# All rows in one place, a table of row scales, and z transposed by VectorE in the dense stage of every layer

### Which function is being tuned?

```python
# _L0_gnn_ref: three layers (L = 3), n = 50000 rows, D = 128, 12500 edges sorted by dst
h = x
h_list = [x]
for l in range(3):
    msg = relu(h[src] + edge_attr)
    agg = segment_sum(msg, dst, num_segments=n)
    z = (1.0 + eps[l]) * h + agg
    u = z @ W1[l] + b1[l]                       # 128 -> 256
    u = gamma[l] * (u - u.mean(0)) * rsqrt(u.var(0) + 1e-5) + beta[l]
    u = relu(u)
    h = relu(u @ W2[l] + b2[l])                 # 256 -> 128
    h_list.append(h)
y = concatenate(h_list, axis=1) @ lin_w + lin_b # 512 -> 128

x = layernorm(x + y)
g = x @ W.T
x = layernorm(x + g + segment_sum(g[src], dst, num_segments=n))
```

### Which lines change?

All rows live in one DRAM tensor: h1 and h2 are now names for z_rows. The dense stages of layers 0 and 1 store the unscaled h there once, and the scaled copy z_new with its store is gone. The puts of layers 1 and 2 go over rows of h, after every reader of h in that layer has landed. A table in DRAM holds one factor for each row: 1 + eps at first, and GpSimd puts 1.0 at each dst with 98 indirect transfers of one element a row for each of two layers. SyncE loads the table late in the dense stage before, in two layouts, by eight pieces of five transfers, and VectorE multiplies z by it in layers 1 and 2. By by_blocks, which is true in all three layers, every z is loaded in blocks by four transfers with runs of 128 bytes and transposed by VectorE; the TensorE transposes (L1066) and ScalarE copies of z are no longer issued.

```diff
+def by_blocks(n):
+
+    return 0 <= n < GROUPS * LAYERS
+
+
+def blocks_through(n):
+    return sum(by_blocks(m) for m in range(n + 1))
+
+
+def plain_through(n):
+    return n + 1 - blocks_through(n)
+
+
+def z_landed(n):
+
+    return sum(64 if by_blocks(m) else 16 for m in range(n % ZS, n + 1, ZS))
...
+PLACES = [0, 14, 28, 2 * (PAIRS - PAIR_0), 54, 68, 82, 96, GROUPS]
+PIECES = len(PLACES) - 1
+
+
+def piece_step(k):
+
+    return max(64 + 4 * k, PLACES[k + 1] + 2)
...
-    H = [None, rows_dram("h1_rows"), rows_dram("h2_rows")]
     HT = [None, rows_dram("h1_cols"), rows_dram("h2_cols")]
+
     Z = rows_dram("z_rows")
+    H = [None, Z, Z]
     Y0 = rows_dram("y0_rows")
+
+    U = [None] + [nc.dram_tensor(f"scale{l}", [GROUPS * GROUP, 1], F32).ap() for l in (1, 2)]
...
+        scale_b = sb("scale_b", [P, GROUPS, 16])
+        scale_r = sb("scale_r", [P, GROUPS, R])
...
-            def store_z(l, g):
-
-                k = g % 2
-                sp.wait_ge(z_new_up, l * GROUPS + g + 1)
-                sp.dma_start(Z[ORDER[g]].rearrange("p (r d) -> p r d", r=R), z_new[k][:, :, :]).then_inc(z_stored[k], 16)
+            def fill_scales():
+                sp.wait_ge(scale_up, 2)
+                sp.dma_start(U[1].rearrange("(p n) o -> p (n o)", p=P), scale_r[:, :, :].rearrange("p g r -> p (g r)")).then_inc(scale_fill, 16)
+                sp.dma_start(U[2].rearrange("(p n) o -> p (n o)", p=P),
+                             scale_b[:, :, :].rearrange("p g j -> p (g j)")[:, 0:GROUPS * R]).then_inc(scale_fill, 16)
+
+            def load_scales(l, k):
+
+                lo, hi = ORDER[PLACES[k]], ORDER[PLACES[k + 1] - 1] + 1
+                if k == 0:
+                    sp.wait_ge(scale_put, 16 * TILES * l)
+                if l > 1:
+                    sp.wait_ge(z_scaled, GROUPS * (l - 2) + PLACES[k + 1])
+                with nc.allow_non_contiguous_dma("a scale for each row"):
+                    for b in range(4):
+                        sp.dma_start(scale_b[32 * b:32 * (b + 1), lo:hi, :],
+                                     U[l].rearrange("(g c j) o -> c g (j o)", c=32, j=16)[:, lo:hi, :]).then_inc(scale_in, 16)
+                    sp.dma_start(scale_r[:, lo:hi, :],
+                                 U[l].rearrange("(g p r) o -> p g (r o)", p=P, r=R)[:, lo:hi, :]).then_inc(scale_in, 16)
...
@@ -354,17 +401,14 @@
                         need = sp.value_load(put_need[0:1, k, g // 2:g // 2 + 1], min_val=16 * CT, max_val=8 * CT * CHUNKS)
                         sp.wait_ge(put_done[k], need + 8 * CT * CHUNKS * l)
                         plain(sp)
-                if l == LAYERS - 1:
-                    if g >= ZS:
-                        sp.wait_ge(block_T, g - ZS + 1)
-                    else:
-                        sp.wait_ge(z_T, n - ZS + 1)
+                if n >= ZS:
+                    sp.wait_ge(z_T, plain_through(n - ZS))
+                    sp.wait_ge(block_T, blocks_through(n - ZS))
+                if by_blocks(n):
                     for b in range(4):
                         sp.dma_start(z[q][32 * b:32 * (b + 1), :].rearrange("c (b a) -> c b a", a=32),
                                      Z_blocks[ORDER[g], b].rearrange("(c b) a -> c b a", c=32)).then_inc(z_in[q], 16)
                 else:
-                    if n >= ZS:
-                        sp.wait_ge(z_T, n - ZS + 1)
                     sp.dma_start(z[q][:, :], Z[ORDER[g]]).then_inc(z_in[q], 16)
...
@@ -458,7 +504,9 @@
                             store_hT(l, i - 2)
                         if 0 <= i - 3 < GROUPS:
                             store_h(l, i - 3)
-                            store_z(l + 1, i - 3)
+                        for k in range(PIECES):
+                            if i == piece_step(k):
+                                load_scales(l + 1, k)
...
+                stored, layers = (row_stored, l - 1) if l < LAYERS else (z_stored, 0)
                 for t in range(c * CT, (c + 1) * CT):
                     by_tile = c in DST_ORDER[-2:]
                     if l and (by_tile or t == c * CT):
                         last = t if by_tile else (c + 1) * CT - 1
                         need = pool.value_load(reach[0:1, last:last + 1], min_val=16, max_val=16 * PAIRS)
                         for kk in range(2):
-                            pool.wait_ge(z_stored[kk], need + 16 * PAIRS * (l - 1))
+                            pool.wait_ge(stored[kk], need + 16 * PAIRS * layers)
...
+            def put_scales(l):
+                pool.wait_ge(scale_fill, 32)
+                for t in range(TILES):
+                    pool.indirect_dma_start(U[l], bass.IndirectOffsetOnAxis(put_i[:, t:t + 1], 0), ones[:, 0:1], None,
+                                            bounds_check=NODES - 1, oob_is_err=False).then_inc(scale_put, 16)
...
                 else:
+
+                    for q in range(XS):
+                        pool.wait_ge(x_in[q], 16 * len(range(q, (l + 1) * GROUPS, XS)))
+                    for k in range(RING):
+                        pool.wait_ge(src_in[k], 16 * sum(SIZES[m % NSC] for m in range(k, (l + 1) * NSC, RING)))
                     for k in range(2):
-                        pool.wait_ge(z_stored[k], 16 * PAIRS * l)
+                        pool.wait_ge(dst_in[k], 8 * TILES * (l + 1))
                 for c in PUT_ORDER:
                     put_rows(l, c)
+                if l < LAYERS - 1:
+                    put_scales(l + 1)
                 for c in DST_ORDER:
                     gather_dst(l + 1, c)
...
+            def start_scales():
+                dve.tensor_copy(scale_r[:, :, :], self_w[:, 1:2].unsqueeze(2).to_broadcast([P, GROUPS, R])).then_inc(scale_up, 1)
+                dve.tensor_copy(scale_b[:, :, :], self_w[:, 2:3].unsqueeze(2).to_broadcast([P, GROUPS, 16])).then_inc(scale_up, 1)
...
-                if l == 0:
-                    dve.scalar_tensor_tensor(hd[:, t, :], hd[:, t, :], self_w[:, 0:1], tot[n % TS][:, :], ALU.mult, ALU.add).then_inc(z_row_up, 1)
-                else:
-                    dve.tensor_tensor(hd[:, t, :], hd[:, t, :], tot[n % TS][:, :], ALU.add).then_inc(z_row_up, 1)
+                dve.scalar_tensor_tensor(hd[:, t, :], hd[:, t, :], self_w[:, l:l + 1], tot[n % TS][:, :], ALU.mult, ALU.add).then_inc(z_row_up, 1)
...
+            def scale_z(n):
+
+                l, g = divmod(n, GROUPS)
+                if g == 0:
+                    dve.wait_ge(scale_in, 80 * PIECES * l)
+                dve.wait_ge(z_in[n % ZS], z_landed(n))
+                if by_blocks(n):
+                    rows, scale = z[n % ZS][:, :].rearrange("p (j a) -> p j a", a=32), scale_b[:, ORDER[g], :]
+                else:
+                    rows, scale = z[n % ZS][:, :].rearrange("p (r d) -> p r d", d=D), scale_r[:, ORDER[g], :]
+                dve.tensor_tensor(rows, rows, scale.unsqueeze(2).to_broadcast(list(rows.shape)), ALU.mult).then_inc(z_scaled, 1)
+
+            def transpose_blocks(n):
+
+                dve.wait_ge(z_in[n % ZS], z_landed(n))
+                if n >= GROUPS:
+                    dve.wait_ge(z_scaled, n - GROUPS + 1)
+                dve.wait_ge(u_up, 2 * max(n - 1, 0))
+                dve.transpose(zT[n % 2][:, :].rearrange("p (l c h) -> p h l c", l=4, c=32), z[n % ZS][:, :]).then_inc(block_T, 1)
...
-                dve.wait_ge(z_stored[k], 16 * (PAIRS * l + g // 2))
-                dve.tensor_scalar(z_new[k][:, :, :], psR[:, :].rearrange("p (r d) -> p r d", d=D), self_w[:, l + 1:l + 2], None,
-                                  ALU.mult).then_inc(z_new_up, 1)
...
                     if l == 0 and s == TILES // 2:
                         order_tables()
+                        start_scales()
                     if l == 0 and s == TILES // 4:
                         centre_weights()
                     if s == TILES + 3:
                         sum_h(l)
                 assert batch_norm(l) == BN_STEPS
                 if l < LAYERS - 1:
+                    n = l * GROUPS
+                    for g in range(4):
+                        if l:
+                            scale_z(n + g)
+                        if by_blocks(n + g):
+                            transpose_blocks(n + g)
                     for g in range(GROUPS):
+                        if l and g + 4 < GROUPS:
+                            scale_z(n + g + 4)
                         copy_h(l, g)
+                        if g + 4 < GROUPS and by_blocks(n + g + 4):
+                            transpose_blocks(n + g + 4)
                 else:
                     for g in range(4):
-                        transpose_blocks(g)
+                        scale_z(l * GROUPS + g)
+                        transpose_blocks(l * GROUPS + g)
                     for i in range(GROUPS + 1):
                         if i + 4 < GROUPS:
-                            transpose_blocks(i + 4)
+                            scale_z(l * GROUPS + i + 4)
                         if i >= 1:
```

(50 more changed lines are left out.)

### What does the profiler show before the change?

How to read it: one execution, slowest core, us unless ns; L and a number is a source line. 1 busy time by engine, 2 the same in 40 slices (tenths; PEclk the granted TensorE clock), 3 DMA queues, 4 the chain that set the end, 5 groups by cost and what they waited for, 6 DMA issues and landing times.

```text
span 2446.6 us, 46059 instructions
## 1 busy us (share of the span) xinstructions
PE 2254.2 (92%) x12779; PEld 1639.0 (67%) x12779; DVE 1295.2 (53%) x4790; ACT 1261.2 (52%) x3025; POOL 1198.2 (49%) x1195
## 2 busy tenths in 40 slices
PE   6989979999998898999999899799999999978884
PEld 6989945555555885555555689566666666668873
DVE  5777733333332663333333267466666666669985
ACT  2344436666663444666666344233333333358884
POOL 6777567424223777723322477761114211257774
PEclk9999989999999999999999999899999999999998
DMA  7899948779776885877977687798888888866685
GB/s 242 280 351 329 350 159 286 270 261 315 260 265 233 239 247 187 288 266 267 310 260 255 225 250 238 185 257 223 224 223 237 234 217 225 225 201 217 204 282 177
DMA packets 556805, 609.36 MB, mean 249 GB/s; under 512 B 259851, under 2 KB 300014, under 8 KB 556554
## 3 DMA queue, kind: packets, MB, share of 16 engines
q1 hardware_dynamic: 518922, 534.31, 68.5%
q0 software_dynamic: 37632, 72.11, 10.3%
HBM read 328.73 MB, written 282.50 MB: 250 GB/s over the span
## 4 chain that ended last, share of the span: by engine, by line
PE 73%; issue 8%; POOL 7%; DVE 6%; DMA 3%; ACT 2%; SPq 1%; POOLq 0%; ACTq 0%; DVEq 0%
PE ps L1077 21%; PE ps L1083 21%; PE ps L1102 11%; PE ps L997 4%; POOL got L516 4%; PE ps L1066 4%; PE ps L1091 4%; PE ps L1022 3%; DVE ystat L909 2%; PE ps L1042 2%; DMA got<-h_rows,src_i 2%; PE ps L1013 1%; POOL hd L546 1%; PE ps L1047 1%; PE ps L1178 1%
## 5 line engine op out<-in xcount | busy, mean ns | idle before, releaser
L546 POOL DMA_INDIRECT hd<-z_rows,dst_i x294 | 293.6, 999 | 902.6 <-DMA z_rows<-z_new 815.8
L1077 PE MATMUL ps<-zT,w 128*128 128x512 f32 x1176 | 558.3, 597 | 12.0 <-DVE zT L818 8.9
L1083 PE MATMUL ps<-vT,w 128*128 128x512 f32 x1176 | 553.3, 593 | 0.0
L1243 ACT ACTIVATE vT<-ps,bn_bias,bn_scale 128x512 f32<-128x512 f32 x588 | 456.6, 777 | 58.6 <-PE ps L1077 20.0
L803 DVE COPY row<-ps 128x512 f32<-128x512 f32 x196 | 135.5, 691 | 607.9 <-PE ps L1091 581.8
L1077 PEld LDWEIGHTS ps<-zT,w 128*128 128x128 f32 x1176 | 224.7, 192 | 294.8 <-issue 276.9
L554 POOL DMA_INDIRECT z_rows<-hd,put_i x294 | 286.5, 974 | 105.5 <-issue 83.5
L997 PE MATMUL ps<-xg 128*128 128x128 f32 (+1 forms) x2352 | 317.5, 281 | 4.7 <-DMA xg<-h_rows 4.5
L997 PEld LDWEIGHTS ps<-xg 128*128 128x128 f32 (+1 forms) x2352 | 294.2, 197 | 5.5 <-DMA xg<-h_rows 5.5
L1083 PEld LDWEIGHTS ps<-vT,w 128*128 128x128 f32 x1176 | 200.7, 191 | 141.0 <-issue 141.0
L1261 ACT ACTIVATE hT<-ps,b_c 128x512 f32<-128x512 f32 x194 | 133.3, 687 | 261.3 <-PE ps L1083 261.3
(11 more groups left out here) (171 smaller groups left out, 3910.7 us busy)
## 6 DMA issues: line engine op xcount, KB each, us to landing
z_rows<-z_new SPq DMA_DIRECT2D x344, 256.0 KB
z<-z_rows SPq DMA_DIRECT2D x294, 256.0 KB, 3.6
h_cols<-hT SPq DMA_DIRECT2D x196, 256.0 KB, 2.6
h_rows<-row SPq DMA_DIRECT2D x196, 256.0 KB, 2.8
xg<-h_rows SPq DMA_DIRECT2D x196, 256.0 KB
got<-h_cols SPq DMA_DIRECT2D x98, 256.0 KB
ea<-h_cols SPq DMA_DIRECT2D x98, 256.0 KB
xg<-y_rows SPq DMA_DIRECT2D x98, 256.0 KB
```

The lines of the kernel that those rows point to most:

```text
L546: pool.indirect_dma_start(hd[:, t, :], None, rows, bass.IndirectOffsetOnAxis(dst_i[:, t:t + 1], 0), bounds_check=rows.shape[0] - 1, oob_is ...
L1077: pe.matmul((psU0, psU1)[c][:, :], w1[:, c * D:(c + 1) * D], zT[n % 2][:, :], start=True, stop=True).then_inc(u_up, 1)
L1083: last = pe.matmul(psH[:, :], w2[:, c, :], vT[n % 2][:, c, :], start=c == 0, stop=c == 1)
L1243: act.activation(vT[n % 2][:, c, :], (psU0, psU1)[c][:, :], ACT.Relu, bias=bn_bias[:, c:c + 1], scale=bn_scale[:, c:c + 1]).then_inc(v_up, 1)
```

### How fast was the old version?

| | before |
|---|---|
| median of 3 runs | 2450.34 us (2444.89 to 2452.38) |
| the profiled execution | 2448.7 us, span 2446.6 us |
| mean granted TensorE clock | 0.974 |
| TensorE matmul busy | 2254.2 us (92%) |
| VectorE busy | 1295.2 us (53%) |
| ScalarE busy | 1261.2 us (52%) |
| GpSimd busy | 1198.2 us (49%) |
| DMA | 556805 packets, 259851 of them under 512 B; 609.36 MB, mean 249 GB/s |

### What did the forecast say?

Dense stages of layers 0 and 1 were to alternate between TensorE at 3.74 and DMA near 4 us a group; 0.32 us saved on 196 groups is 63 us, so 2450 - 63 + 3 = 2390 us, range 2342 to 2450.

### What happened to the run time?

The edit cost 7.7% of the run time.

| | before | after |
|---|---|---|
| median of 3 runs | 2450.34 us | 2639.51 us (2632.38 to 2644.56) |
| ratio | 1 | 1.077, 95% interval 1.0751 to 1.079 |
| span of the profiled execution | 2446.6 us | 2637.6 us |
| TensorE matmul busy | 2254.2 us (92%) | 2228.5 us (84%) |
| VectorE busy | 1295.2 us | 1474.2 us |

The account below looks back on a forecast made before the run.

Parts of the forecast that it names:

- the sum: Whole kernel: 2450 us, less 63 us saved in the dense stages, plus 3 us for later puts, gives 2390 us.
- TensorE is freed of 0.56 us a group and would need 3.74 us: Dense stages, layers 0 and 1: dropping four z transposes of 0.141 us cuts TensorE from 4.30 to 3.74 us a group.
- VectorE stays below the new pace: Dense stages: transpose 1.07, copy 0.69 and layer 1 scaling 0.7 us make 2.5 us a group, below TensorE's 3.74.
- The new limit is DMA, near 4 us a group: Dense stages, layers 0 and 1: 3.3 us of stores and z plus about 0.7 us extras; pace 3.98 us a group.
- The strongest way to slower: Dense stages: 128 byte packets cost more in a full queue, z 2.8 us, group 4.4, kernel about 2472; chance of slower 0.12.
- The later puts hide behind the batch statistics, 3 us: End of message stages: later puts stay hidden as GpSimd still gathers until the stage ends; 3 us allowed.
- The table is part of 0.7 us a group of extra DMA time: Dense stages: puts, gathers, scale puts, fine-grained table loads and early next-layer loads add about 0.7 us of DMA a group.
- Layer 2 and the last stage stay as they are: Layer 2 and the last stage: no change in time expected.

### Why was the prediction wrong?

The prediction was 2390 us, with a range of 2342 to 2450 us and a chance of 0.80 for faster. Measured were 2639.51 us against 2450.34 us.

**The main cause is the time that SyncE takes to issue transfers, a term that the sum did not have.** SyncE issues all plain transfers. A z in blocks needs four transfers that keep it busy for 2.57 to 2.59 us, where one plain load took 0.32 to 0.70 us. With the two stores (0.61 and 0.43 us) and a gap of 1.9 us in every second group at the register loads, a group costs SyncE 4.72 us, and each of eight pieces of the scale table 2.9 us more. By these, 98 groups and eight pieces come to an estimated 486 us of the 501. TensorE's work in a group had fallen below 4 us. So the stores went out late, VectorE's copy waited 589.8 us for landings of row stores, and each of the two dense stages grew from 420 to 501 and 503 us. Three runs show it: with half of the block transfers issued by ScalarE, the same 972328 packets, the stages took 397 and 403 us and the kernel 2435.26 us; with SyncE's register loads cut to a quarter, and every transfer as it was and on the same queue, they took 452 and 450 us and the kernel 2537.25 us; and in the kernel before, the plain z load issued as eight transfers raised them from 420 to 604 and 610 us and the kernel to 2831.83 us, at a mean DMA share of 0.55 and with 21952 short packets more, where the change has 465440 more.

The Trainium skill, "DMA: Bandwidth & Descriptors", section "Issuing engines are not separate DMA queues", says that issuing from several engines only saves the sequencer's time to initiate a transfer. The run with ScalarE agrees: with bytes and packets unchanged it took 104 and 100 us off the stages. The Trainium skill adds, in the same section, that this time is usually small beside the transfer; here it was not, with 3.6 us of issues a group in stages whose mean DMA share was 0.74, and the measurement decides. What makes a single issue long stays open: the same h_cols store took 0.32 us before, 0.61 us behind four block transfers, and once 5.41 us under the table's puts.

Point by point:

- *TensorE is freed of 0.56 us a group and would need 3.74 us.* Nearly right: 0.45 us instead of 0.56. With half of the block transfers issued by ScalarE, a group took 3.85 us in the stretches in which TensorE was full (13 groups in 50 us), against 4.30 before. In the changed kernel itself TensorE was no longer what the stage waited for.
- *VectorE stays below the new pace, with 0.7 us for the scaling, 1.07 us for the transpose and 0.69 us for the copy.* Right: 0.67, 1.11 and 0.69 us.
- *The new limit is DMA, near 4 us a group.* This is the step that failed. The size of the DMA time held: with half of the block transfers issued by ScalarE the stages average 396.9 / 98 = 4.05 and 403.3 / 98 = 4.12 us a group at a mean DMA share of 0.98 and 0.95, which is 3.97 and 3.91 us of DMA time. It was a limit, but not the first one: in the changed kernel a group took 5.12 us. I compared the engines that compute and the DMA engines, and left out the engine that issues. Its price stood in the trace of the kernel before: one block transfer of layer 2 took SyncE 0.627 us at the median. In layer 2 a group has 5.95 us, and so this was hidden.
- *The strongest way to slower is that a z in short packets takes 2.8 us of DMA time instead of 1.74, a group 4.4 us and the kernel 2472 us.* The side was right, the mechanism was not: the mean DMA share was 0.74, 3.8 us a group, and the run with ScalarE kept every short packet and was faster. The sum was wrong too. It left out the 0.7 us a group for puts, gathers and table that the main sum has; with them a group takes an estimated 5.1 us and the kernel about 2600 us. That this lies near the measured 2639.51 us is luck, as the mechanism is not this one.
- *The later puts hide behind the batch statistics, 3 us.* Undersized: the two gaps ahead of the dense stages grew by 9.5 and 8.6 us. The puts now wait until every reader of h has landed. The first put started 10.6 us before the last tile of messages in layer 1 of the kernel before (918.8 against 929.4 us), and 2.9 us before it in the changed kernel (1012.4 against 1015.3 us), where the last plain read of h was issued at 1007.6 us. With all other parts of the change and z of layers 0 and 1 loaded plain, the gap ahead of the dense stages stayed at 20.6 and 22.1 us, against 13.2 and 14.5 us before, and with the table's traffic left out it stayed at 22.5 and 23.3 us, so neither the block loads nor the table make it. That the wait does was not tried by itself.
- *The table is part of 0.7 us a group of extra DMA time.* Its cost lay elsewhere: without its traffic the stages were 31 and 30 us shorter (470 and 473 us), of which eight pieces at 2.9 us of SyncE are 23 us. The rest fits the stretch at 450 to 500 us, where the table's puts run: 94 matmul instructions with them, 124 without.
- *Layer 2 and the last stage stay as they are.* Right: 593.0 us against 596.1 us.

The single place for rows saved nothing that bound: with it and its table, and z of layers 0 and 1 loaded plain, the kernel took 2474.22 us, 0.9% over the kernel before, although it no longer stores the scaled copy.

### What carries over to other kernels?

The engine that issues transfers is an engine like the others: add up the durations of its issues for one turn of the loop, with register loads and waits between, and set the sum beside the compute engines before a transfer is cut into pieces. A layout that hid its issues in a slow stage (5.95 us a group) may not fit in a faster one (3.85 us with TensorE full). When every engine and the DMA share are below full, look at the queue's own timeline; issues without a pause name the cause, and moving some to an engine with time to spare is the test.

### What did the runs show of the hardware?

- A transfer of 64 KB in runs of 128 bytes kept the issuing engine for 0.62 to 0.64 us at the median, on SyncE as on ScalarE, in kernels whose dense stages had a mean DMA share of 0.74 and of 0.98. A plain one of 256 KB took 0.32 us after a pause, 0.43 to 0.70 us behind another plain one, and 0.61 us behind four block transfers. Pieces of 32 KB in runs of 2 KB, eight in a row, took 0.42 us at the median and 0.48 us from start to start. In these rows the time of an issue follows neither the bytes nor the number of transfers alone.
- A register load of SyncE from the table of needed puts took 0.26 us at the least and 0.43 us at the median of 294; two of them with the handling of their values held up the issues for 1.9 us.
- 98 indirect puts of one element a row slowed the dense stage: at 450 to 500 us of the changed kernel 94 matmul instructions, where the same kernel without the table's traffic had 124, and 126 GB/s at a DMA share of 0.81. An h_cols issue there took 5.41 us in place of 0.61.
- TensorE's granted clock was 0.96 and 0.94 of full speed as the mean of the two dense stages in which it idled between groups, with single stretches of 50 us from 0.90 to 1.00, and 1.00 in the stretches where it was busy throughout.
